# Attention stage: one job list over all heads, and the softmax bounds of a head in one batch

### What is the reference?

```python
x = x + attn(layernorm(x))      # latent attention, 16 heads of 128, 4096 tokens
x = x + ffn(layernorm(x))       # gated, hidden size 8192
# in attn:
kv = (c_kv @ Wkvb).reshape(b, s, H, NOPE_DIM + V_DIM)
scores = einsum('bhqd,bhkd->bhqk', q_full, k_full) * scale
scores = where(causal, scores, finfo.min)
probs = softmax(scores, axis=-1)
attn = einsum('bhqk,bhkd->bhqd', probs, v)
```

### Which lines change?

One list `gjobs` holds the jobs of all heads. The first scores of a head are emitted before the last two jobs of the head before are finished; that head's store follows its last job. The units of the next head start at the third job. The bounds leave `emit_qT`: `emit_bounds` computes those of all 16 tiles at the head's start, into a tile `bnd` with two halves, one `Ln` and one `Exp` for 16 columns.

```diff
-                            cc.waitt("dve", kb2_tok[hb])
-                            cc.ins("dve", ... tensor_tensor(out=qabs[par], in0=qh[i], in1=qh[i], op=mult))
-                            cc.ins("dve", ... tensor_reduce(sm[:, 20:21], qabs[par], op=add))
-                            cc.ins("dve", ... tensor_tensor(out=sm[:, 20:21], in0=sm[:, 20:21], in1=kb2[:, hb:hb + 1], op=mult))
-                            cc.ins("act", ... activation(out=sm[:, 21:22], in_=sm[:, 20:21], func=AF.Ln))
-                            cc.ins("act", ... activation(out=sm[:, 21:22], in_=sm[:, 21:22], func=AF.Exp, scale=0.5))
-                            cc.ins("dve", ... tensor_scalar(out=sm[:, par:par + 1], in0=sm[:, 21:22], scalar1=-1.05, scalar2=-1.0))
...
+                    def emit_bounds(h):
+                        hsl = h % 2
+                        hb = h % 2
+                        cc.waitt("dve", qh_toks[hsl])
+                        cc.waitt("dve", kb2_tok[hb])
+                        cc.waitt("dve", bnd_guard[hsl])
                         for i in range(NO):
+                            cc.wait("dve", "tV", cc.state["sems"]["tV"])
+                            cc.ins("dve", ... tensor_tensor(out=qsq_sb, in0=qh[i], in1=qh[i], op=mult))
                             cc.wait("dve", "tV", cc.state["sems"]["tV"])
+                            cc.ins("dve", ... tensor_reduce(bnd[hsl * NO + i], qsq_sb, op=add))
+                        cc.ins("dve", ... tensor_scalar(bnd[16 columns], scalar1=kb2[:, hb:hb + 1], op0=mult))
+                        cc.ins("act", ... activation(bnd[16 columns], func=AF.Ln))
+                        cc.ins("act", ... activation(bnd[16 columns], func=AF.Exp, scale=0.5))
+                        cc.ins("dve", ... tensor_scalar(bnd[16 columns], scalar1=-1.05, scalar2=-1.0))
+                        bnd_tok[hsl] = cc.tok("tV")
...
-                                                func=AF.Exp, bias=sm[:, par:par + 1],
+                                            func=AF.Exp, bias=bnd[:, hsl * NO + i: hsl * NO + i + 1],
...
-                        emit_qT(0)
-                        for jidx in range(nj):
-                            for u in fill_at.get(jidx, []):
-                                emit_unit(h + 1, u)
-                            for ip in prep_at.get(jidx, []):
-                                emit_qT(ip)
-                            emit_S(jidx)
-                            if jidx >= 2:
-                                emit_TAC(jidx - 2)
-                        emit_TAC(nj - 2)
-                        emit_TAC(nj - 1)
-                        flush_o()
...
+                                pos = base + 2 + (u * (nj - 2)) // (2 * NKS)
+                                fill_map.setdefault(pos, []).append((h + 1, u))
...
+                    for g in range(NG):
+                        if g in head_start:
+                            h = head_start[g]
+                            qh_load(h + 1)
+                            emit_bounds(h)
+                            emit_qT(h, 0)
+                        for (h1, u) in fill_map.get(g, []):
+                            emit_unit(h1, u)
+                        for (hh, ip) in prep_map.get(g, []):
+                            emit_qT(hh, ip)
+                        emit_S(gjobs[g])
+                        if g >= 2:
+                            emit_TAC(gjobs[g - 2])
+                    emit_TAC(gjobs[NG - 2])
+                    emit_TAC(gjobs[NG - 1])
+                    flush_o()
```

More of the change, by code:

```diff
@@ L571, in build_program @@
                 kb2 = stB.enter_context(nc.sbuf_tensor("kb2", [128, 2], F32))
+                bnd = stB.enter_context(nc.sbuf_tensor("bnd", [128, 2 * NO], F32))
                 Pbuf = stB.enter_context(nc.sbuf_tensor("Pbuf", [128, 3 * 1024], BF16))
@@ L590, in ph_b @@
                     kpe_tok = cc.tok("tV")
-                    gjc = [0]
                     qh_toks = [None, None]
-                    qh_free = [None, None]
+                    qh_free = [[], []]
                     ast_free = [None, None]
@@ L603, in ph_b @@
                     km_dma_guard = [None, None]
-                    bnd_guard = [None]
+                    bnd_tok = [None, None]
+                    bnd_guard = [None, None]
                     e_prev = [None, None]
@@ L619, in ph_b @@
                     pacc_free = [None, None]
+                    pending_o = []
                     def qh_load(h):
+                        if h >= H:
+                            return
                         hsl = h % 2
                         dq = "dQ0" if hsl == 0 else "dQ1"
-                        cc.waitt("gp", qh_free[hsl])
+                        for t in qh_free[hsl]:
+                            cc.waitt("gp", t)
                         qsrc = bass.AP(q_sc, h * HD,
@@ L827, in emit_qT @@
[L827 to L831, removed]
-                            sq_tok = cc.tok("tA")
-                            cc.waitt("dve", sq_tok)
-                            cc.waitt("dve", negmT_guard[par])
-                            cc.ins("dve", lambda e, par=par:
-                                   e.tensor_scalar(out=sm[:, par:par + 1], in0=sm[:, 21:22],
-                                                   scalar1=-1.05, scalar2=-1.0,
-                                                   op0=ALU.mult, op1=ALU.add),
-                                   inc="tV")
@@ new lines, in emit_bounds @@
+                        cc.wait("dve", "tV", cc.state["sems"]["tV"])
+                        cc.ins("dve", lambda e:
+                               e.tensor_scalar(out=bnd[:, hsl * NO: hsl * NO + NO],
+                                               in0=bnd[:, hsl * NO: hsl * NO + NO],
+                                               scalar1=kb2[:, hb:hb + 1], scalar2=None,
+                                               op0=ALU.mult),
+                               inc="tV")
+                        vtok = cc.tok("tV")
@@ new lines, in emit_bounds @@
+                        cc.waitt("act", vtok)
+                        cc.waitt("act", bnd_guard[hsl])
+                        cc.ins("act", lambda e:
+                               e.activation(out=bnd[:, hsl * NO: hsl * NO + NO],
+                                            in_=bnd[:, hsl * NO: hsl * NO + NO],
+                                            func=AF.Ln),
+                               inc="tA")
+                        cc.wait("act", "tA", cc.state["sems"]["tA"])
+                        cc.ins("act", lambda e:
+                               e.activation(out=bnd[:, hsl * NO: hsl * NO + NO],
+                                            in_=bnd[:, hsl * NO: hsl * NO + NO],
+                                            func=AF.Exp, scale=0.5),
+                               inc="tA")
@@ new lines, in emit_bounds @@
+                        atok = cc.tok("tA")
+                        cc.waitt("dve", atok)
+                        cc.ins("dve", lambda e:
+                               e.tensor_scalar(out=bnd[:, hsl * NO: hsl * NO + NO],
+                                               in0=bnd[:, hsl * NO: hsl * NO + NO],
+                                               scalar1=-1.05, scalar2=-1.0,
+                                               op0=ALU.mult, op1=ALU.add),
+                               inc="tV")
@@ new lines, in emit_bounds, with flush_o @@
+                        bnd_tok[hsl] = cc.tok("tV")
+                        qh_free[hsl].append(bnd_tok[hsl])
+                    def flush_o():
+                        while pending_o:
+                            hsl2, par2, i2, o_tok2 = pending_o.pop(0)
+                            half = ptrP_rot[0] % 2
+                            ptrP_rot[0] += 1
+                            stg = STG[half]
+                            cc.waitt("pe", o_tok2)
+                            cc.waitt("pe", ptrP_war[half])
+                            cc.ins("pe", lambda e, par2=par2, stg=stg:
+                                   e.transpose(stg[:, 0:128],
+                                               obf[:, par2 * 128:(par2 + 1) * 128],
+                                               idn_b[:]), inc="tP")
+                            otr = cc.tok("tP")
+                            obf_free[par2] = otr
+                            cc.waitt("dve", otr)
+                            cc.waitt("dve", ast_free[hsl2])
+                            cc.ins("dve", lambda e, i2=i2, stg=stg, hsl2=hsl2:
+                                   e.tensor_copy(out=astage[:, hsl2 * TOK + i2 * 128: hsl2 * TOK + (i2 + 1) * 128],
+                                                 in_=stg[:, 0:128]),
+                                   inc="tV")
+                            ptrP_war[half] = cc.tok("tV")
@@ new lines, in emit_qT @@
+                    def emit_qT(h, i):
+                        hsl = h % 2
+                        par = i % 2
+                        half = ptrP_rot[0] % 2
```

(229 more changed lines are left out.)

269 lines of the change are left out of this document (6 added, 263 removed).

### What does the profiler show before the change?

How to read it: one execution, slowest core, us unless ns; L and a number is a source line. 1 busy time by engine, 2 the same in 40 slices (tenths; PEclk the granted TensorE clock), 3 DMA queues, 4 the chain that set the end, 5 groups by cost and what they waited for, 6 DMA issues and landing times.

```text
span 9414.4 us, 96866 instructions; the slowest of 8 cores (9298.6 to 9414.4 us)
## 1 busy us (share of the span) xinstructions
PE 5692.1 (60%) x33872; PEld 3025.8 (32%) x33872; DVE 3192.9 (34%) x7374; ACT 1202.5 (13%) x2953; POOL 338.2 (4%) x823
## 2 busy tenths in 40 slices
PE   2665754454555555555553777777785377777777
PEld 2664332233333333333321222332232122233333
DVE  1332633333333333333323333333332333333333
ACT  0000122222222222222200000000000000000000
POOL 2001000000000000000001000000000100000000
PEclk8666966666666666666676888888897688888889
DMA  4112200000000000000033333222323333333322
GB/s 140 54 54 93 76 1 5 5 5 10 5 5 5 5 5 5 5 5 5 3 127 98 107 105 97 98 96 97 99 90 134 98 107 107 101 98 99 99 96 89
DMA packets 196105, 597.74 MB, mean 63 GB/s; under 512 B 15152, under 2 KB 15280, under 8 KB 164528
## 3 DMA queue, kind: packets, MB, share of 16 engines
q1 hardware_dynamic: 182832, 518.14, 16.6%
q0 software_dynamic: 12800, 73.41, 2.4%
HBM read 551.65 MB, written 39.85 MB: 63 GB/s over the span
## 4 chain that ended last, share of the span: by engine, by line
PE 50%; DMA 22%; DVE 16%; issue 8%; ACT 2%; POOL 1%; DVEq 1%; SPq 0%; ACTq 0%; POOLq 0%
PE psCD L1312 8%; PE psCD L1321 7%; PE pex L1359 6%; DMA kmsc<-kamb 5%; DMA wtmp<-wuT 5%; PE pvb L1359 5%; PE psA L353 5%; DMA wtmp<-wgT 5%; DVE PTs L923 3%; PE pvb L943 3%; PE pacc L943 3%; PE psB L857 3%; DMA wtmp<-wdT 2%; PE psCD L1116 2%; PE pex L642 2%
## 5 line engine op out<-in xcount | busy, mean ns | idle before, releaser
L1312 PE MATMUL psCD<-xn,wg_bf 128*128 128x512 bf16 x4096 | 995.5, 399 | 1104.0 <-DVE gated L1340 963.0
L1312 PEld LDWEIGHTS psCD<-xn,wg_bf 128*128 128x128 bf16 x4096 | 415.3, 102 | 1649.7 <-issue 1214.0
L943 PE MATMUL pvb<-v_tm,PTs 128*128 128x128 bf16 x2048 | 266.3, 281 | 1097.6 <-DVE PTs L923 1001.8
L1321 PE MATMUL psCD<-xn,wu_bf 128*128 128x512 bf16 x4096 | 925.8, 379 | 0.0
L885 ACT ACTIVATE Pbuf<-psB,sm 128x1024 bf16<-128x1024 f32 (+3 forms) x863 | 687.9, 797 | 1702.5 <-DVE psB L870 1032.2
L1330 ACT ACTIVATE silu<-psCD 128x512 f32<-128x512 f32 x256 | 152.9, 597 | 3603.1 <-PE psCD L1312 3603.1
L1340 DVE TENSOR_TENSOR gated<-silu,psCD 128x512 bf16<-128x512 f32 x256 | 173.2, 686 | 1276.5 <-PE psCD L1321 1276.5
L857 PE MATMUL psB<-kfull,qTb 128*128 128x512 bf16 (+1 forms) x1152 | 550.8, 526 | 68.8 <-DVE sm L817 36.3
L1359 PE MATMUL pex<-gated,wd_bf 128*128 128x512 bf16 x2048 | 523.8, 377 | 68.8 <-DVE gated L1340 30.1
L1321 PEld LDWEIGHTS psCD<-xn,wu_bf 128*128 128x128 bf16 x4096 | 400.8, 98 | 483.2
L943 PEld LDWEIGHTS pvb<-v_tm,PTs 128*128 128x128 bf16 x2048 | 165.9, 119 | 1195.0 <-issue 1188.8
(11 more groups left out here) (130 smaller groups left out, 6037.6 us busy)
## 6 DMA issues: line engine op xcount, KB each, us to landing
wtmp<-wgT SPq DMA_DIRECT2D x128, 1024.0 KB, 6.9
wtmp<-wuT SPq DMA_DIRECT2D x128, 1024.0 KB, 7.0
wtmp<-wdT SPq DMA_DIRECT2D x128, 1024.0 KB, 6.1
xring<-x POOLq DMA_DIRECT2D x32, 1024.0 KB, 5.1
wstC<-wo SPq DMA_DIRECT2D x32, 1024.0 KB, 6.4
xringC<-x POOLq DMA_DIRECT2D x16, 1024.0 KB, 5.4
y<-wtmp SPq DMA_DIRECT2D x16, 1024.0 KB, 3.9
wst<-wqa SPq DMA_DIRECT2D x16, 768.0 KB, 5.3
```

What stands on the lines that cost most here:

```text
L943: e.matmul(ACCB[par][:, 0:128], PTs[:, jp * 1024 + g * 512 + cch * 128: jp * 1024 + g * 512 + (cch + 1) * 128], v_tm[:, hb * S + kt * 128: ...
L1312: e.matmul(ps4[:, gb * 512: gb * 512 + w], wg_bf[:, sb * DC * SUP + dcx * SUP + hcx * 128: sb * DC * SUP + dcx * SUP + (hcx + 1) * 128], x ...
L1321: e.matmul(ps4[:, ub * 512: ub * 512 + w], wu_bf[:, sb * DC * SUP + dcx * SUP + hcx * 128: sb * DC * SUP + dcx * SUP + (hcx + 1) * 128], x ...
```

### How fast was the old version?

| what | value |
|---|---|
| time, median of 2 runs | 9490.34 us (9426.01 and 9554.67) |
| profiled execution: time, span | 9415.9 us, 9414.4 us |
| attention stage | about 1180 to 4700 us of the span |
| TensorE busy in it | 50 to 54% of each slice |
| VectorE, ScalarE busy in it | about 33%, 26% |
| granted TensorE clock in it | 0.61 to 0.65 |
| chain of the whole span | PE 50%, DMA 22%, DVE 16%, issue 8% |
| of it the DMA kmsc<-kamb | 5% |

### Did it help?

The edit saved 2.7% of the run time.

The changed kernel took 9197.54 us (median of 12 runs, 9079 to 9379), the kernel before 9496.78 us (10 runs, 9367 to 9771) beside it. The ratio is 0.973, with a 95% interval of 0.966 to 0.980, taken over executions in which no die was held to a lower clock than the other. So the kernel is faster; whether by more than 2% is not settled, as the interval ends at 2.0%. The profiled execution took 9174.88 us, its span is 9173.4 us.

A forecast was written before the change was run, and what follows sets the result against it. No engine was taken as full in attention; short jobs handed between engines, with in-order VectorE delaying TensorE, set the time. 12.6 + 3.4 + 4 - 12.2 = 7.8 us a head, 125 us in all, from about 9420 to 9300 us, range 9150 to 9440.

The forecast's parts named there:

- may also raise TensorE's clock a little: Attention stage: denser work might lift TensorE's clock slightly; given no size, only a reason for the range 9150 to 9440 us.
- 0.9 us for each of 14 tiles, and 3.4 us for the first two: Per-tile bounds in attention: removing them from the path returns 12.6 us a head for 14 tiles, 3.4 us for two.
- Carrying two jobs across should return some 4 us: Between heads: ScalarE's gap from one head's last exponential to the next shrinks, returning some 4 us a head.
- the tile term: Query tiles in attention: per-tile bounds leaving the path return 12.6 us a head for 14 tiles plus 3.4 us for two.
- 12.2 us of batch, counted whole: Before a head's first scores: sixteen squares and reductions cost about 12.2 us, all counted because TensorE has almost nothing to do.
- The largest stall stays: Attention stage: VectorE's wait for the key maximum's trip through memory, some 42 us a head, stays where it was.
- The feared slower outcome: Attention: if per-tile bounds were already hidden, the batch adds 12 us a head less 4, about 9550 us; slower by over 2%: 0.07.

### Why was the prediction right on the direction and half the size?

**Main cause.** The kernel is faster because the 16 bounds of a head no longer interrupt VectorE tile by tile; some half of what this gave came through TensorE's clock. With the batch alone and heads still finished one by one, the middle of a head (from its third exponential to its 47th) took 120.2 us, as in the changed kernel (120.0), against 144.8 before; with the job list alone it took 144.1. Times 16 heads, the middle gave back 397 us, the head's end (from its last exponential to the third of the next head) took 117, and the stage fell by 285 us; the kernel's ratio is 0.973 (0.966 to 0.980), so about 250 of some 9420 us. The prediction was 125 us, to 9300 us, with most of its chance, 0.66, on a change within 2%.

**The step that failed: TensorE's clock was in no term of the sum.** The prediction only allowed that denser work "may also raise TensorE's clock a little". The granted clock in the middle of a head rose from 0.65 to 0.78, and the median matmul of the key projection went from 634 to 380 ns, from the low to the high of two levels. How much that is worth was shown by adding work: six matmuls of zeros per job, put where TensorE waits for VectorE, took the kernel before to 0.88 and its middle from 144.8 to 129.3 us. At that rate the change's rise is worth some 8.8 us a head, 141 us in all, about half of the gain. It is an estimate, and may be too low, since the fillers take time themselves. In both cases TensorE stood idle less: in the middle of the ninth head 51.7 us before, 41.1 with the fillers and 41.4 in the changed kernel, though as a share of the stretch that is 36, 32 and 35%. "TensorE: Matmul & The Clock Gate" of the Trainium skill (Part 1) says that the throttled state is the default and that activity releases it; the trace agrees, 0.65 to 0.88 by added matmuls alone.

**"0.9 us for each of 14 tiles, and 3.4 us for the first two": too little for the tiles in the middle.** That was 16.0 us a head for the per-tile bounds. Less the estimate for the clock, the middle, with 12 of the tiles, gave 16.0 us, 1.3 us each. The head's end, where the other four are prepared, grew by 7.3 us although the batch in it fills 13.0, so those four gave 5.7: with the batch alone the next head's first exponential came 9.2 us later than before, which leaves 3.8 us to the first two, and the third then followed it 1.9 us sooner, which is the next two. So the two sizes hold at the head's end, and together it is 21.7 us of the 27.6 us that the bounds took on VectorE. The prediction let scores and transposes hide half of the work of each of 14 tiles; over all 16 they hid a fifth. For the 12 tiles this hangs on the estimate: 0.9 us would be right if the clock were worth 14.0 us of the middle's 24.8. Against that stand the two kernels with fillers, whose clocks differ by only 0.07 and whose middles differ by 19.9 us.

**"Carrying two jobs across should return some 4 us": nothing.** With the list alone a head without the wait for the key maximum took 174.3 us against 172.5. The first exponential came 5 us sooner and the third 2 us later, as the carried jobs, and the first unit of the next head, which the list moves to the third job, still had to be done between them. On top of the batch it is the same: the list brings the first exponential forward by 4.9 us and the third not at all. Whether carrying alone, with the units left in their places, would return something stays open. That this cancels most of the tile term's error is luck: 16.0 + 4 was predicted and 21.7 + 0 measured.

**"12.2 us of batch, counted whole": right.** It fills 13.0 us, and TensorE waits 15.4 us a head there before the next scores. Without 15 of its 16 squares and reductions the head's end fell from 21.7 to 10.2 us, 0.77 us for each where 0.70 was counted, and no later job gave any of it back.

**"The largest stall stays": right.** VectorE's wait for the key maximum was 42 us a head before and 43 after.

Without the clock the sum is 21.7 - 13.0 = 8.7 us a head, 139 us, close to the 125 predicted. The feared slower outcome, bounds that were hidden already, is refuted by the middle of the head, which lost 24.8 us.

### What carries over to other kernels?

Where an in-order engine sits in a hand-to-hand chain, a small operation chain with a round trip to another engine can cost most of its length each time (by the estimate above four fifths, 21.7 of 27.6 us a head); batch it, and then look at where the batch stands, for here it still costs 13 us at each head's start. If TensorE's granted clock in the stage is between its two levels, price it as a term: compare one matmul's duration at both levels, and try a filler to see what the clock is worth. Overlap across a boundary is worth what it brings forward a few jobs later, not at the first job: here the first exponential gained 5 us and the third none.

### What was not expected of the hardware?

Useless work made the kernel faster: with six zero matmuls in each of 863 jobs the head without the trip fell from 172.5 to 156.3 us, and from 155.2 to 143.1 in the changed kernel. The job that waits for 128 values to go to memory and back took 47 to 48 us in two profiled executions and 41 to 43 in six, with the same code; why stays open. Equal code behind attention differed by up to 363 us between cores of one execution, with a clock of 0.74 and 0.85; the other two pairs of cores of that execution, one on each die, had 0.79 and 0.77.
